# Message-passing kernel: ScalarE's gate copies, row sums and VectorE's row totals put in another order

### What does this kernel compute?

```python
gate = silu(edge_attr @ W1.T + b1) @ W2.T + b2
gate = gate + adapt_logit                     # from two embedding rows of the edge's ends
mj   = node_mult[dst]
agg  = segment_sum(gate * h[dst] * (cw * mj)[:, None], src)   # cw is 0 for distances >= 6
agg  = agg / clip(segment_sum(mj, src), 1e-8, None)[:, None]  # the row totals
x    = layernorm(x + layernorm(x + agg))                      # with gamma and beta inside
deg  = segment_sum(row != col, row)                           # the row sums
w    = -dis[row] * (row != col) * dis[col]    # dis = rsqrt(deg), 0 where deg is 0
tx1  = prop(x); tx2 = 2 * prop(tx1) - x; tx3 = 2 * prop(tx2) - tx1
out  = layernorm(x + (x @ w0 + tx1 @ w1 + tx2 @ w2 + tx3 @ w3 + bias))
```

### What does the change do?

In a turn, ScalarE copies the gate of the next round after it has made the `hot_l` of the next window and ahead of the store of this window; before, the copy stood behind the store, at the head of the next round. The very first gate is copied ahead of the loop. The two row sums at the end of a turn become one at the end of the second and one at the end of the fourth round, and VectorE's two row totals are placed in the same rounds. Behind the loop, ScalarE's 25 sums over the last quarter stand ahead of its copies for the late passes; before, they stood behind them.

```diff
--- before.py
+++ after.py
@@ -716,17 +716,16 @@
                     act.reg_add(after, after, 1)
                     act.reg_mov(need, after)
 
-            def degrees(c, j):
-                for g in range(TOTS):
-                    act.wait_ge(deg_made, (c * ST + j) * TOTS + g + 1)
-                    act.sem_inc(act_tick, 1)
-                    b = j + g * TB
-                    act.activation(deg_junk[:, :CHUNK], chunk_of(b, c), ACT.Copy, accum_out=cell_of(deg_parts, c, b)).then_inc(deg_made, 1)
-
-            def keep_gate(t, u):
-
-                act.wait_ge(gate_summed, t * U + u + 1)
-                act.copy(gate[(u - 2) % U], bk(3, 0, H)).then_inc(gate_copied, 1)
+            def degree(c, j, g):
+                act.wait_ge(deg_made, (c * ST + j) * TOTS + g + 1)
+                act.sem_inc(act_tick, 1)
+                b = j + g * TB
+                act.activation(deg_junk[:, :CHUNK], chunk_of(b, c), ACT.Copy, accum_out=cell_of(deg_parts, c, b)).then_inc(deg_made, 1)
+
+            def next_gate(t, u):
+
+                act.wait_ge(gate_summed, t * U + u + 2)
+                act.copy(gate[(u - 1) % U], bk(3, 0, H)).then_inc(gate_copied, 1)
 
             def turn_rec(t, u):
 
@@ -738,29 +737,31 @@
                 t = c * ST + j
                 for u in range(U):
                     w = EARLY + t * U + u
-                    keep_gate(t, u)
                     turn_rec(t, u)
                     if ahead or u < U - 1:
                         lo_hots(w + 1, u + 1)
+                    next_gate(t, u)
                     store(w, COUNT_BANK[u % 2], before if ahead or u < U - 1 else after)
-                degrees(c, j)
-
+                    if u % 2:
+                        degree(c, j, u // 2)
+
+            act.wait_ge(gate_summed, 1)
+            act.copy(gate[U - 2], bk(3, 0, H)).then_inc(gate_copied, 1)
             lo_hots(EARLY, 0)
             with act.Fori(0, QC - 2) as c, act.Fori(0, ST) as j:
                 turn(c, j, True)
             with act.Fori(0, ST - 1) as j:
                 turn(QC - 2, j, True)
             turn(QC - 2, ST - 1, False)
-            with act.Fori(0, n_more) as k:
-                for u in range(U):
-                    keep_gate(PT + k, u)
-                    turn_rec(PT + k, u)
-            keep_gate(n_more + PT, 0)
-            turn_rec(n_more + PT, 0)
-            keep_gate(n_more + PT, 1)
             for b in range(NB):
                 act.wait_ge(deg_made, (QC - 1) * ST * TOTS + 1 + b)
                 act.activation(deg_junk[:, :CHUNK], counts[:, b, (QC - 1) * CHUNK:QC * CHUNK], ACT.Copy, accum_out=deg_parts[:, QC - 1, b:b + 1]).then_inc(deg_made, 1)
+            with act.Fori(0, n_more) as k:
+                for u in range(U):
+                    turn_rec(PT + k, u)
+                    next_gate(PT + k, u)
+            turn_rec(n_more + PT, 0)
+            next_gate(n_more + PT, 0)
             act.wait_ge(deg_made, (QC - 1) * ST * TOTS + 1 + NB)
             act.sem_inc(loop_left, 1)
 
@@ -1072,19 +1073,22 @@
                     v.reg_add(after, after, 1)
                     v.reg_mov(need, after)
 
-            def totals(c, j):
+            def total(c, j, g):
 
                 made = (c * ST + j) * (TOTS + 1) + TOT0
-                v.wait_ge(mult_in, c * 16 + 16)
-                v.sem_inc(v_tick, 1)
-                v.wait_ge(window_stored, c * CW + CW + STORED0)
-                for g in range(TOTS):
+                if g == 0:
+                    v.wait_ge(mult_in, c * 16 + 16)
+                    v.sem_inc(v_tick, 1)
+                    v.wait_ge(window_stored, c * CW + CW + STORED0)
+                if True:
                     v.sem_inc(v_tick, 1)
                     v.wait_ge(tot_made, made + g)
                     v.sem_inc(v_tick, 1)
                     b = j + g * TB
                     v.scalar_tensor_tensor(out=tot_junk[:, :CHUNK], in0=chunk_of(b, c), scalar=2.0, in1=mult_c,
                                            op0=ALU.mult, op1=ALU.mult, accum_out=tot_now[:, g:g + 1]).then_inc(tot_made, 1)
+                if g < TOTS - 1:
+                    return
                 v.wait_ge(tot_made, made + TOTS)
                 v.tensor_copy(cell_of(tot_parts, c, j, (TOTS - 1) * TB + 1)[:, ::TB], tot_now[:, :]).then_inc(tot_made, 1)
 
@@ -1116,7 +1120,8 @@
                     messages(t, u)
                     if ahead or u < U - 1:
                         window_hots(EARLY + t * U + u + 1, u + 1, False)
-                totals(c, j)
+                    if u % 2:
+                        total(c, j, u // 2)
 
             window_hots(EARLY, 0, False)
             with v.Fori(0, QC - 2) as c, v.Fori(0, ST) as j:
```

### What did one profiled run look like?

The page is one execution under the profiler, slowest core; times in us unless marked ns, Lnnn a source line. Parts: engine busy times, 40 slices in busy tenths (PEclk is TensorE's granted clock), DMA queues, the critical chain, the costliest instruction groups (busy, mean ns, idle before and its releaser), DMA issues.

```text
span 1470.5 us, 33037 instructions
## 1 busy us (share of the span) xinstructions
PE 1085.5 (74%) x5842; PEld 715.4 (49%) x5843; DVE 1055.9 (72%) x2681; ACT 743.2 (51%) x2149; POOL 643.5 (44%) x598
## 2 busy tenths in 40 slices
PE   2897788868777877787778777877778714078895
PEld 2786565634444444444444444444444402078895
DVE  5675888877778777777777777877878782955422
ACT  1443344466666666666676666666676607000001
POOL 5600100056666666666666666666766621000000
PEclk9999999989998998999899899999999957589995
DMA  4555544410100000101010101010111200000000
GB/s 99 149 187 196 168 150 144 140 35 15 17 16 16 16 17 16 27 16 17 15 17 15 17 15 29 16 17 15 17 17 16 18 16 6 16 2 1 0 1 17
DMA packets 78530, 63.46 MB, mean 43 GB/s; under 512 B 47460, under 2 KB 67908, under 8 KB 78378
## 3 DMA queue, kind: packets, MB, share of 16 engines
q1 hardware_dynamic: 56158, 42.62, 10.1%
q0 software_dynamic: 17968, 18.58, 6.9%
q10 hardware_dynamic: 4380, 1.99, 0.6%
HBM read 37.75 MB, written 25.39 MB: 43 GB/s over the span
## 4 chain that ended last, share of the span: by engine, by line
PE 36%; DVE 20%; issue 17%; ACT 11%; ACTq 6%; DVEq 6%; DMA 2%; SPq 1%; POOL 0%; POOLq 0%
PE psum L881 17%; PE psum L907 8%; DVE low L1105 8%; ACT low L710 5%; PE psum L819 5%; ACTq L391 3%; DVE low L1066 3%; PE psum L835 2%; DVE low L1132 2%; DVE low L1103 2%; ACT low L763 2%; DVEq L1066 1%; ACT low L724 1%; DVEq L391 1%; ACTq L710 1%
## 5 line engine op out<-in xcount | busy, mean ns | idle before, releaser
L881 PE MATMUL psum<-low 128*128 128x384 f32 (+1 forms) x1044 | 461.5, 584 | 142.1 <-DVE low L1105 141.8
L569 POOL DMA_INDIRECT low<-hidden_table,low x172 | 214.5, 1247 | 365.1 <-issue 193.0
L1066 DVE TENSOR_SCALAR low<-iota_w,low,win_off 128x350 f16<-128x350 f16 x1120 | 341.4, 372 | 27.3 <-issue 24.3
L881 PEld LDWEIGHTS psum<-low 128*128 128x128 f32 x1044 | 210.9, 216 | 292.1 <-issue 252.5
L710 ACT ACTIVATE low<-iota_w,low 128x128 f16<-128x128 f16 x840 | 263.7, 389 | 120.3 <-issue 120.3
L1105 DVE SCALAR_TENSOR_TENSOR low<-iota_w,low 128x1200 f32<-128x1200 f16 x174 | 255.7, 1470 | 6.3 <-DVE low L1103 0.2
L835 PE MATMUL psum<-low 128*128 128x350 f16 x1120 | 216.7, 325 | 39.0 <-DVE low L1069 31.7
L573 POOL DMA_INDIRECT low<-node_table,low x174 | 208.0, 1195 | 54.8 <-issue 52.1
L570 POOL DMA_INDIRECT low<-emb_table,low x174 | 173.0, 994 | 53.0 <-issue 52.7
L907 PE MATMUL psum<-low,big 128*128 128x144 bf16 x1875 | 123.1, 231 | 71.8 <-DVEq L1211 63.6
L835 PEld LDWEIGHTS psum<-low 128*128 128x128 f16 x1120 | 104.4, 101 | 120.7 <-DVE low L1069 43.7
(11 more groups left out here) (204 smaller groups left out, 941.8 us busy)
## 6 DMA issues: line engine op xcount, KB each, us to landing
hidden_table<-big SPq DMA_DIRECT2D x75, 255.0 KB, 2.5
big<-in_edge_attr_dram SPq DMA_DIRECT2D x75, 195.3 KB, 2.9
low<-emb_table,low POOLq DMA_INDIRECT x174, 2.3
low<-node_table,low POOLq DMA_INDIRECT x174, 3.2
low<-near_lists SPq DMA_DIRECT2D x172, 2.0 KB, 1.6
low<-hidden_table,low POOLq DMA_INDIRECT x172, 2.9
big<-in_edge_attr_dram SPq DMA_DIRECT2D x25, 78.1 KB
hidden_table<-big SPq DMA_DIRECT2D x25, 76.5 KB
```

The source lines that it names most:

```text
L569: gp.indirect_dma_start(rec[u], None, table, bass.IndirectOffsetOnAxis(ap=item[u][:, 0:1].bitcast(I32), axis=0)).then_inc(rec_in[u], 16)
L881: mm = pe.matmul(bk(bank, 0, (hi - lo) * H), hot_m[r], spread[r][:, lo:hi, :].rearrange("p b h -> p (b h)"), start=False, stop=False, skip ...
L1066: hot = v.tensor_scalar(hot_w[u % 2][e], iota_w[:, :WC], code[:, bass.ds(t + e, 1)], cols_of(win_off, w, 1), ALU.subtract, ALU.is_equal)
```

### What were the times without the change?

| what | value |
|---|---|
| median time of the kernel | 1471.13 us |
| profiled execution: its time, its span | 1472.32 us, 1470.5 us |
| PE busy | 1085.5 us (74%) |
| DVE busy | 1055.9 us (72%) |
| ACT busy | 743.2 us (51%) |
| POOL busy | 643.5 us (44%) |
| chain that ended last: PE, DVE, issue, ACT | 36%, 20%, 17%, 11% |

### What happened to the run time?

The kernel now needs 8.5% less time.

The changed kernel takes 1344.55 us (median of 4, 1342.01 to 1353.52) against 1471.19 us: a ratio of 0.9149, interval 0.9104 to 0.9193. It is 127 us faster, where 47 were forecast. Its last stage, the projection, ran at one of two granted clocks, 10 us apart, and by their times the changed kernel's executions were of both kinds (1342 to 1345 and 1353.5).

The account below looks back on a forecast made before the run. It took no engine as full in the loop, with VectorE idle for the gate's copy, and ScalarE's 25 sums as the bound behind it: 1471.1 - 24 (tail) - 23 (loop) = 1424 us, between 1404 and 1444.

Parts of the forecast that it names:

- 24 us from the tail: Behind the loop: ScalarE's 25 sums of 0.98 us, run beside VectorE's totals, leave the chain; 24.5 us, counted as 24.
- 23 us from the loop: In the loop: an estimated 0.55 us saved of a turn's 20.6 us, over 42 turns.
- less is likelier than much more, as TensorE's multiplications stay in the loop: In the loop: the saving was likelier below 0.55 us a turn than much above it.
- room for a row total: In the loop: the total moved to the second round, 0.98 us, falls into VectorE's idle time, about 3.0 us a turn.
- The store ahead of the copy: In the loop: moving the gate's copy ahead of the 0.44 us store gives some 0.35 us where the copy binds.
- The sum that delays the fourth round's gate by 1.2 us: In the loop: a ScalarE sum of about 1 us delays the third round's transposed copy, next one-hot rows and fourth gate.
- 0.55 us net a turn: In the loop: estimated saving of a turn's 20.6 us after the sum's delay, 23 us over 42 turns.
- The strongest way to a slower kernel: In the loop: second-round sum delays TensorE and next gate 1.3 us, costing 55 us, less the tail's 24; slower 0.03.

### Why was the prediction wrong?

**The main cause was not in the sum.** I forecast 24 us from the tail and 23 us from the loop, 1424 us; measured were 1344.55 us, with 100.5 us from the loop, 18.1 from the tail and 10.5 from the last stage. What had no term is TensorE's low clock. Two totals on VectorE and two sums on ScalarE in a row left TensorE with 0.42 us of work in some 3.6 us at every turn's end. The granted clock then fell to 0.50 (1.2 GHz), and the six multiplications that add the messages took 3.74 us instead of 2.26, slow in 41 of 42 turns. In the old order, unread multiplications that held the granted clock at 1.00 (2.4 GHz), with nothing else changed, brought the loop from 879.5 to 813.2 us and the kernel from 1472.2 to 1409.7 us: the low clock cost 66 us there, 1.58 us a turn.

The change removes most of that. Summed over the loop, the additions became 45.5 us shorter (445.9 to 400.4), and the rest of the loop, which is the order's part, 55.0 us. The two loops with unread multiplications divide the 100.5 us otherwise: 813.2 us in the old order and 780.1 in the new one give the order 33 us and the clock 67. But in the new order the added work made the additions 16.1 us shorter and the rest of the loop 17.2 us longer, so this count may take too little for the order. By the two counts the clock's part is 46 to 67 us and the order's 33 to 55, where 23 had been forecast; the runs don't fix it closer.

**The step that failed** was "less is likelier than much more, as TensorE's multiplications stay in the loop". They stay, but their length did not: I took the 3.7 us as given. It could be read before: one instruction, in one place of the turn, 1.5 us longer than in the three others, with the granted clock beside it. The group mean of the whole loop hid it. The 2.78 us that VectorE waited for the gate in the third round, which I read as room for a row total, were themselves half the clock: the median of that wait is 2.80 us in the kernel before and 1.37 us with unread multiplications and the same order. The Trainium skill, page "TensorE: Matmul & The Clock Gate", Part 1, puts the penalty of the warm-up ramp at under 1% of a typical kernel's span. Here the low clock came back in each turn on the path that sets the end; holding it off with unread multiplications saved 62.5 of 1472 us, 4.2%, and the measurement decides.

**Neither half of the loop's change does it alone.** The copy moved ahead of the store gave 23.9 us in the loop, sums and totals split over two rounds 16.0 us, both 95.5 us. Split alone, with the copy still behind the sum, there were two pauses of 2.25 us in a turn and 45 slow additions in 84 first and third rounds; with both there was one of 2.35 us and one of 1.06, and 14 slow additions. The forecast priced the two halves as separate terms; with the additions' own time left out they do add up (21.0 and 25.8 us alone, 48.3 together), so what the two gave beyond their sum was the additions.

**The store ahead of the copy, 0.35 us where it binds: right, and about its size.** With the clock held by unread multiplications, the copy's move alone gave 15.6 / 42 = 0.37 us a turn, nearly all of it in one place: the step from the second to the third round's message fell from 4.98 to 4.65 us.

**The sum that delays the fourth round's gate by 1.2 us: too large.** The step from the third to the fourth round's message grew from 3.69 to 4.06 us, 0.4 us. So the estimate of 0.55 us net a turn was low for the order as well: it was at least 33.1 / 42 = 0.79 and, by the loop without its additions, 55.0 / 42 = 1.31.

**The tail: mechanism right, 24 us too much.** ScalarE's sums did leave the chain, and the tail fell from 67.1 to 49.0 us, 18.1. I had let the late passes end at about 1224 us; but the sums had begun beside the last two of them. The timeline before, 1222 to 1232 us, has the first of ScalarE's sums (L763) at 1225.06 and the last additions (L881) from 1228.92, ending near 1231.2:

```profile
1225.06 0.86 ACT L763 ACTIVATE low<-big 128x784 f16<-128x784 f16 x1
...
1228.92 2.26 PE L881 MATMUL psum<-low 128*128 128x432 f32 x6 [0.83 <-DVE low L1105]
```

So 6 of the 24.5 us were hidden already. The chain follows only what ended last, and dropped the passes from 1226 on.

**The strongest way to a slower kernel, 1502 us,** needed the sum in the second round to delay the loop by 1.3 us a turn. The wait for the gate fell instead, from 43.8 us in 58 rounds to 4.9 in 65.

### What carries over to other kernels?

Before a change to a turn of several engines is priced, compare the same TensorE instruction by its position in the turn, with the granted clock beside it; if one position is slow behind a bunch of work on other engines, breaking the bunch can be worth as much as the waits that it removes. Unread multiplications in the pause tell in one run what the clock costs. The order can then be priced with the clock held on both sides, if the rest of the loop is compared as well: in the changed kernel that rest grew by as much as the additions shrank. Two changes that shorten pauses need not add up: each alone can leave, or make, a pause that is still followed by the low clock.

### What did the runs show of the hardware that was not expected?

The clock that fell in the loop is one thing; the last stage showed another. From the memset behind the loop to the end, seven of the eight profiles, before among them, took 220.3 to 221.1 us, and the changed kernel's 210.2. The difference is the projection, small transposes and products behind a pause of 1.3 us in which VectorE finishes the third product. It took 27.8 us before and 17.2 after. The window view before, then after, on these stretches:

```profile
1410.00:1430.00 20.00, 18.41 (x275) 17.91 (x273) 7.25 (x18) 1.01 (x3) 0.00 (x0) 0.98 0.00 1
1430.00:1450.00 20.00, 20.00 (x107) 19.83 (x107) 1.21 (x2) 6.62 (x18) 0.00 (x0) 0.50 0.00 0
```

```profile
1290.00:1310.00 20.00, 18.42 (x280) 17.93 (x277) 7.25 (x18) 1.00 (x3) 0.00 (x0) 1.00 0.00 1
1310.00:1330.00 20.00, 15.31 (x136) 13.86 (x134) 5.66 (x7) 8.09 (x23) 0.00 (x0) 0.95 0.00 1
```

In the profile before, the clock falls to 0.50 2 us after the projection has begun and stays there, with TensorE busy throughout; in the profile after, it stays at 1.00 to the projection's end, and the stage is 10 us shorter. The work ahead of it is the same. Times in two groups 8 to 10 us apart appear only in the two kernels whose 25 sums run ahead of the late passes (1342 to 1345 and 1353.5 us; with the unread multiplications 1344 to 1346 and 1355.5 to 1355.7 us). The split alone also spread widely, from 1456.7 to 1466.9 us, but without two groups, and the others have four executions or few more, so this may be chance. Why the clock falls or stays was not tried and is open; it is 10 of the change's 127 us at most.
